# Three attention stages rebuilt: maxima of two heads per instruction, two rings of PSUM banks, one bank for values

## The edit

- A maximum tile of both heads of a pair goes to two adjacent banks, and one reduction reads both.
- PSUM: four banks in two pairs for what VectorE reads (M: maxima, turned -max, turned outputs, values' projection, output projection), three banks in turn for what ScalarE reads (Sc: scores, turned inputs, q and k projections), one bank for probability x values. Every use of a ring is numbered in the order of its mark.
- Scores, and in the causal attention the mask products, are issued for both heads of a pair in turn. `prob` has 12 tiles in place of 8.
- The casts of q and k to bf16 parts move from ScalarE to GpSimd (but for batch 0). In the causal attention ScalarE takes the four projections with their biases, and GpSimd multiplies with cos and sin; VectorE did both in one pass before.
- The transfers of -max are issued by sync, not ScalarE. Those of k's parts for batch 0 are issued by ScalarE. Transfers and `base` get later marks; marks are in steps now and no longer scaled per stage. `Ks` is filled as 32-bit words.

```diff
-                M, Sc, V, G = flat[:, 0:3, :], flat[:, 3:5, :], flat[:, 5:7, :], flat[:, 7, :]
+                M, Sc, V = flat[:, 0:4, :].rearrange("p (e k) t -> p e k t", e=2), flat[:, 4:7, :], flat[:, 7, :]
...
+                m_at = {("max", g, c): max_at(g, c) for g in range(NGB) for c in range(8)}
+                m_at.update({("neg", g): max_at(g + 1, 0) + 0.6 for g in range(NGB)})
+                m_at.update({("oturn", g): 16 * g + 22.2 for g in range(NGB)})
+                m_at.update({("v", b): begin(b) + 24.2 for b in range(B)})
+                m_at.update({("out", b): 64 * b + 78.2 for b in range(B)})
+                s_at = {("score", n): n - n % 2 + 0.3 + 0.01 * (n % 2) for n in range(64 * B)}
+                s_at.update({("turn", b): begin(b) + 12.7 for b in range(B)})
...
+                m_place = {u: i for i, u in enumerate(sorted(m_at, key=lambda u: m_at[u]))}
+                s_place = {u: i for i, u in enumerate(sorted(s_at, key=lambda u: s_at[u]))}
...
+                def m_free(pe, u):
+                    if m_place[u] >= 2:
+                        pe.wait_ge(S("m_read"), m_place[u] - 1)
+                def s_free(pe, u):
+                    if s_place[u] >= 3:
+                        pe.wait_ge(S("s_read"), s_place[u] - 2)
...
+                def vector_maxima(dve):
+                    for g in range(NGB):
+                        for c in range(8):
+                            u = ("max", g, c)
+                            yield m_mark(u)
+                            m_wait(dve, u)
+                            both = mx[:, g % 2, :].rearrange("p (k c) -> p k c", k=2)
+                            dve.tensor_reduce(both[:, :, c], m_bank(u)[:, :, 0:keys[c % NT]], AX.X,
+                                              ALU.max).then_inc(S("m_read"), 1)
...
+                        gp.tensor_copy(parts[:, 0], q32[:, :, :]).then_inc(S("high_ready"), 1)
...
+                def sync_maxima(sp):
+                    for g in range(NGB):
+                        yield m_mark(("neg", g)) + 0.4
+                        m_done(sp, ("neg", g))
+                        if g:
+                            sp.wait_ge(S("negmax_placed"), 32 * g)
+                        own = 2 * (g % NG)
+                        for par in range(2):
+                            at_row = HALF * par + LAST
+                            sp.dma_start(Qs[at_row:at_row + 1, g // NG % 4, own:own + 2, :],
+                                         negm[8 * par:8 * par + 8, g % 2, :]).then_inc(S("negmax_placed"), 16)
+                def tensor_maxima(pe):
...
+                            m_free(pe, u)
+                            bank, q = m_bank(u), j * P
+                            for par in range(2):
+                                lo = HALF * par
+                                i = pe.matmul(bank[:, par, 0:keys[j]], Qs[lo:lo + LAST, b % 4, pair, q:q + P],
+                                              Ks[lo:lo + LAST, b % 4, pair, 0:keys[j]], start=True, stop=not causal)
+                            if causal:
+                                for par in range(2):
+                                    lo = HALF * par
+                                    pe.matmul(bank[:, par, q:q + HALF], tri_table("maxL0", lo), tri_table("maxR0", lo),
+                                              start=False, stop=False)
...
+                            i.then_inc(S("m_written"), 1)
...
+                def tensor_scores(pe):
+                    for n in range(0, 64 * B, 2):
...
+                        for par in range(2):
+                            u, lo = ("score", n + par), HALF * par
+                            s_free(pe, u)
+                            i = pe.matmul(s_bank(u)[:, q0:T], Ks[lo:lo + HALF, b % 4, pair, kt * P:(kt + 1) * P],
+                                          Qs[lo:lo + HALF, b % 4, pair, q0:T], start=True, stop=not causal)
...
+                def tensor_values(pe):
...
+                            yield 4 * a + 6.5 + half * (0.05 if kt == NT - 1 else 2.0)
...
+                                    if g:
+                                        pe.wait_ge(S("av_taken"), g)
```

More of the change, by code:

```diff
@@ L37 @@
 DEPTH = 28
-LEAD_IN = 110
+LEAD_IN = 104
+DEEP = 12
+ONE_PAIR = 1.0019378662109375
 HALF = P // 2
@@ new lines, in attention_all, with m_bank, s_bank @@
+                s_place = {u: i for i, u in enumerate(sorted(s_at, key=lambda u: s_at[u]))}
+                assert len(set(m_at.values())) == len(m_at) and len(set(s_at.values())) == len(s_at)
+                def m_bank(u):
+                    return M[:, m_place[u] % 2]
+                def s_bank(u):
+                    return Sc[:, s_place[u] % 3, :]
+                def m_free(pe, u):
+                    if m_place[u] >= 2:
+                        pe.wait_ge(S("m_read"), m_place[u] - 1)
@@ L400, in tri_table @@
                     return kb(name)[lo:lo + HALF, :]
[L402 to L413, removed]
@@ L468, in vector_batch @@
                     i.then_inc(S("moments"), 1)
[L469 to L482, removed]
+                    yield m_mark(("v", b))
+                    m_wait(dve, ("v", b))
                     dve.wait_ge(S("vaug_set"), min(b + 1, 3))
@@ L597, in tensor_gated @@
[L597 to L602, removed]
+                        turn(pe, ly, s_bank(("lturn", b))).then_inc(S("s_written"), 1)
+                        yield m_at["logits", b]
@@ L736, in gpsimd_batch @@
                         own = again
-                    yield t + 5.0
+                    yield t + 8.0
                     if b:
-                        gp.wait_ge(S("turned"), b)
+                        s_wait(gp, ("turn", b - 1))
                     for j in range(NT):
@@ L772, in scalar_core @@
                 def scalar_core(act):
-                    for g in range(NGB):
-                        for u in range(16):
-                            n, kt = 16 * g + u, u // GH
-                            yield at(n) + 0.35
-                            if n >= 8 and n % 4 == 0:
-                                act.wait_ge(S("av_done"), n // 4 - 1)
-                            act.wait_ge(S("scored"), n + 1)
-                            act.activation(prob[:, n % 8, first_query[kt]:T], Sc[:, n % 2, first_query[kt]:T],
-                                           ACT.Exp, scale=scale).then_inc(S("exped"), 1)
@@ L783, in scalar_maxima @@
-                def scalar_maxima(act):
-                    for k, (g, m) in enumerate(order):
-                        if m < 16:
-                            continue
-                        yield max_at(g, m) + 1.6
-                        act.wait_ge(S("max_read"), k + 1)
-                        if g:
-                            act.wait_ge(S("negmax_placed"), 32 * g)
-                        own = 2 * (g % NG)
-                        for par in range(2):
-                            at_row = HALF * par + LAST
-                            act.dma_start(Qs[at_row:at_row + 1, g // NG % 4, own:own + 2, :],
-                                          negm[8 * par:8 * par + 8, g % 2, :]).then_inc(S("negmax_placed"), 16)
+                    for n in range(64 * B):
+                        u, kt = ("score", n), n % 16 // GH
+                        yield s_mark(u)
+                        if n >= DEEP and n % 4 == 0:
+                            act.wait_ge(S("av_done"), (n - DEEP) // 4 + 1)
+                        s_wait(act, u)
+                        act.activation(prob[:, n % DEEP, first_query[kt]:T], s_bank(u)[:, first_query[kt]:T],
+                                       ACT.Exp, scale=scale).then_inc(S("s_read"), 1)
@@ L816, in scalar_batch @@
+                    targets = {"q": (q32, 0, bq), "k": (q32, 1, bk)}
                     if swapped:
[L817 to L831 removed]
@@ L832, in scalar_batch @@
-                    yield t + (21.5 if swapped else 16.0)
-                    act.wait_ge(S("rest_ready"), b + 1)
-                    act.activation(parts[:, 1], r32[:, :, :], ACT.Copy).then_inc(S("mid_ready"), 1)
-                    yield at(64 * b + 75)
-                    act.wait_ge(S("o_back"), b + 1)
+                        targets.update(qs=(ro, 0, swapped[2]), ks=(ro, 1, swapped[3]))
+                    for name in names:
+                        to, n, bias = targets[name]
+                        yield s_mark((name, b))
+                        s_wait(act, (name, b))
+                        if name == "q" and b:
+                            act.wait_ge(S("rest_ready"), b)
+                        act.activation(to[:, n, :], s_bank((name, b)), ACT.Identity, bias=bias).then_inc(S("s_read"), 1)
@@ new lines, in scalar_batch @@
+                    if b == 0:
+                        if swapped:
+                            act.wait_ge(S("rotated"), 1)
+                        else:
+                            s_done(act, ("k", 0))
+                        act.activation(parts[:, 0], q32[:, :, :], ACT.Copy).then_inc(S("high_ready"), 1)
```

(124 more changed lines are left out.)

425 lines of the change are left out of this document (180 added, 245 removed).

## The computation

```python
h = layernorm(x)                       # layer 0: a second layernorm, with gamma and beta
q, k, v = h @ Wq + bq, h @ Wk + bk, h @ Wv + bv      # 16 heads of 8
# layer 1: q and k are rotated by cos and sin of the token
s = q @ k.T * 8 ** -0.5                # 512 x 512 for each of 8 x 16 heads
# layer 1: causal mask; layer 3: s[0, -1] = s[-1, 0] = -1e9
o = softmax(s) @ v
x = x + o @ Wo + bo                    # layer 3: no bo
```

## The kernel as it stood

| what | before |
|---|---|
| time, median of 3 | 3156.8 us (3155.18 to 3157.17) |
| span of the profiled execution | 3142.6 us |
| TensorE (PE), share of the span | 2346.1 us, 75% |
| VectorE (DVE) | 2149.6 us, 68% |
| ScalarE (ACT) | 1558.5 us, 50% |
| GpSimd (POOL) | 1147.9 us, 37% |
| reductions for the maxima, L433 | 1536, 880.9 us busy |
| exponentials, L780 | 1536, 776.5 us busy |

### One profiled run, no edit

One profiled execution on the slowest core, in us unless ns is written; L12 is line 12 of the kernel. 1 busy time (PEld: TensorE's weight loads), 2 busy tenths in 40 slices (PEclk: granted clock), 3 DMA queues, 4 the chain that ended last, 5 costly groups with the idle time before them and its releaser, 6 DMA issues. The chain is left out here.

```text
span 3142.6 us, 49400 instructions
## 1 busy us (share of the span) xinstructions
PE 2346.1 (75%) x17438; PEld 1176.4 (37%) x17438; DVE 2149.6 (68%) x4458; ACT 1558.5 (50%) x3005; POOL 1147.9 (37%) x1200
## 2 busy tenths in 40 slices
PE   2999997877488888575656778777526937988896
PEld 1233332545244444354642333333216832233332
DVE  4888895877576666365237889999652247888784
ACT  1677773111155556233336766766312214766675
POOL 3222202434212120133344667776573443223200
PEclk9999998777599999677877988999758967899998
DMA  5111100000111210201760000000017942211110
GB/s 170 40 29 34 29 15 1 1 1 1 31 35 35 40 34 21 61 22 24 254 202 0 0 1 1 0 0 1 6 44 231 303 113 41 45 35 36 31 24 14
DMA packets 132742, 157.55 MB, mean 50 GB/s; under 512 B 20560, under 2 KB 113872, under 8 KB 131888
## 3 DMA queue, kind: packets, MB, share of 16 engines
q1 hardware_dynamic: 122832, 140.44, 17.0%
q0 software_dynamic: 6592, 13.56, 1.2%
q10 hardware_dynamic: 3072, 0.40, 0.1%
HBM read 96.09 MB, written 25.59 MB: 39 GB/s over the span
## 5 line engine op out<-in xcount | busy, mean ns | idle before, releaser
L433 DVE TENSOR_REDUCE a_mx<-banks 128x1 f32<-128x512 f32 (+3 forms) x1536 | 880.9, 617 | 279.6 <-PE banks L909 150.8
L780 ACT ACTIVATE a_prob<-banks 128x512 f32<-128x512 f32 (+3 forms) x1536 | 776.5, 545 | 418.3 <-PE banks L932 193.4
L909 PE MATMUL banks<-a_Ks,a_Qs 63*128 63x512 bf16 (+3 forms) x1536 | 511.4, 378 | 66.7 <-DVE a_mx L433 47.2
L932 PE MATMUL banks<-a_Qs,a_Ks 64*128 64x512 bf16 (+3 forms) x1536 | 520.3, 371 | 50.8 <-ACT a_prob L780 44.7
L960 PE MATMUL banks<-a_prob,a_vaug 128*32 128x256 f32 (+2 forms) x5632 | 453.1, 395 | 1.0 <-ACT a_prob L780 0.9
L2094 POOL TENSOR_TENSOR m_hc<-m_h,m_cs 128x512 f32<-128x512 f32 x256 | 332.2, 1319 | 131.8 <-DVE m_h L1959 129.0
L1959 DVE TENSOR_TENSOR_SCAN m_h<-banks,m_u 128x512 f32<-128x512 f32 x256 | 301.3, 1211 | 21.1 <-issue 21.1
L2242 PE MATMUL banks<-m_hc,kc 128*128 128x512 f32 x512 | 292.2, 655 | 9.6 <-DVE m_yf L2076 8.5
L909 PEld LDWEIGHTS banks<-a_Ks,a_Qs 63*128 63x128 bf16 x1536 | 128.5, 95 | 439.7 <-DVE a_mx L433 232.3
L2150 ACT ACTIVATE banks<-m_dt,acoef 128x512 f32<-128x512 f32 x256 | 174.9, 688 | 137.4 <-DVE m_h L1959 136.5
L932 PEld LDWEIGHTS banks<-a_Qs,a_Ks 64*128 64x128 bf16 x1536 | 138.3, 93 | 178.9 <-ACT a_prob L780 138.7
(11 more groups left out here) (411 smaller groups left out, 4518.8 us busy)
## 6 DMA issues: line engine op xcount, KB each, us to landing
c_wbuf<-in_w2e SPq DMA_DIRECT2D x71, 512.0 KB, 4.1
b_wbuf<-in_w1e SPq DMA_DIRECT2D x39, 578.0 KB, 4.3
a_Ks<-a_parts SPq DMA_DIRECT2D x288, 64.0 KB
a_Qs<-a_parts SPq DMA_DIRECT2D x288, 64.0 KB
rows_in<-in_unused SPq DMA_DIRECT2D x1, 4579.5 KB, 16.9
c_yb<-rows_in SPq DMA_DIRECT2D x71, 64.5 KB, 4.3
a_mixed_in<-rows_back SPq DMA_DIRECT2D x16, 256.0 KB, 3.8
a_Qs<-a_negm ACTq DMA_DIRECT2D x192, 2.0 KB
```

What stands on the lines that cost most here:

```text
L433: dve.tensor_reduce(mx[:, g % 2, col:col + 1], M[:, k % 3, 0:keys[j]], AX.X, ALU.max).then_inc(S("max_read"), 1)
L780: act.activation(prob[:, n % 8, first_query[kt]:T], Sc[:, n % 2, first_query[kt]:T], ACT.Exp, scale=scale).then_inc(S("exped"), 1)
L909: i = pe.matmul(M[:, k % 3, 0:keys[j]], Qs[lo:lo + LAST, b % 4, pair, j * P:(j + 1) * P], Ks[lo:lo + LAST, b % 4, pair, 0:keys[j]], start= ...
L932: i = pe.matmul(Sc[:, n % 2, q0:T], Ks[lo:lo + HALF, b % 4, pair, kt * P:(kt + 1) * P], Qs[lo:lo + HALF, b % 4, pair, q0:T], start=True, s ...
```

## Forecast, written ahead of the run

It took VectorE as busiest in the unmasked attentions and waits among three engines as the causal limit. Gains of 27 + 27 + 60 = 114 us from 3156.8 gave 3043 us, 8 times in 10 between 2960 and 3115 us.

## Timing with the edit

Faster: a run takes 3.0% less time than it did.

The kernel takes 3061.0 us (median of 4, 3059.45 to 3062.32) where the kernel before takes 3157.0 us: a ratio of 0.9697, 95% interval 0.9681 to 0.9712, 96 us less.

The account below looks back on a forecast made before the run.

Parts of the forecast that it names:

- VectorE's fixed cost: All attentions: two heads per reduction save 0.153 us for each of 768 pairs, 117 us of VectorE, 39 us per attention.
- the busiest engine of both unmasked attentions: First and last attention: VectorE works 69.92 and 67.13 of 80 us, with ScalarE some ten us behind.
- 27 us each: First and last attention: about 0.7 of the 39 us saved on VectorE shows on the path.
- the two terms: The gains forecast for the first and the last attention, 27 us each, from merged reductions.
- Fill and drain: Left as they are in the forecast, with no gain counted.
- a gain of 60 us by fewer waits: Causal attention: waits for reductions (91.6 us) and masked scores (135.4 us) shrink, giving back about 60 us.
- half as many hand-overs of the maxima: Causal attention: one hand-over per pair of heads, part of the about 60 us, with no size of its own.
- mask products that alternate between two heads: Causal attention: mask products alternate between the array's two halves, part of the about 60 us, no size of its own.
- less work for VectorE: Causal attention: 39 us from merged reductions and 24 us from four passes a batch given up, counted within the 60.
- Pool and the sync queue are off the path: Pool and sync take ScalarE's casts and the issue of -max transfers; both called off the path, no cost counted.
- Casts off ScalarE: ScalarE sheds casts to Pool; no gain of its own was counted for this.
- The strongest counter-case: Unmasked attentions: TensorE stands at maxima pairs still being reduced, 205 us against 117 saved, about 3245 us; slower 0.10.

## Review

### Why the prediction was right in sum and wrong in its parts

Forecast was 3043 us, 114 less than before; measured were 3061.0 us, 96 less.

**The main cause.** The largest part of the 96 us hangs on the ring of PSUM banks over which TensorE hands scores to ScalarE. It has three banks now where it had two, and scores are issued for two heads in turn, while the ring of the maxima, read by VectorE, went from three banks to four. With the transfers of -max (each query's negated maximum, copied into the stack of q) issued by ScalarE the changed kernel takes 3028.8 us; with one score bank unused and scores issued one head at a time it took 3143.5, only 17 us less than the kernel before on the same chip, and with all three banks and single issue 3058.9. So the bank is worth some 85 us there and the pairing some 26 to 30. This is not the bank's worth in the kernel before, since the changed ring also carries the turned inputs and the q and k projections.

TensorE runs one fixed order for both readers, and a score that waits for a bank also holds back the maxima behind it, and the other way round. The bank must therefore not come from the other ring: in the kernel before, a bank moved from the maxima to the scores made it 3214.2 us, for the wait of TensorE's weight loads for exponentials fell from 138.7 to 13.1 us and that for reductions rose from 236.8 to 494.8. The change could feed both rings since it gave up the second bank of the values and the bank of the projections. It lowers the first of these waits to 44.7 us and the second to 202.6, in sum from 375.5 to 247.3. What the fourth bank of the maxima is worth by itself was not measured.

**VectorE's fixed cost was the largest mechanism forecast, and it is a side effect.** The step said that one instruction per pair saves 153 ns, 117 us in all, of which 0.7 shows on the path in the two unmasked attentions. The 153 ns come from durations read one by one (286 ns for 128 elements, 686 for 512), and these durations overlap. The reductions of the whole kernel were busy for 880.9 us before and 809.9 after, 71 us less or 92 ns a pair. Back to back, the overlap is larger: in the first attention the changed kernel's 256 pair reductions are busy for 301.3 us, and split into 512 single ones for 316.3 us, 59 ns a pair. The Trainium skill (Vector Engine (DVE) Microarchitecture Reference, Measured stream behaviour on trn2) puts the fixed cost at about 75 ns per instruction after queue overlap. By that figure 768 instructions fewer would save an estimated 58 us. The 59 ns a pair in the first attention's trace are near it, and the 71 us measured lie between 58 and the 117 forecast. Nor was VectorE the limit: with one reduction per head the changed kernel took 3076.6 us, 16 more, and in the kernel before, 76 ns off each reduction of two attentions gained 14 us: in the first attention the reductions were busy for 32.7 us less, and VectorE idled 24.1 us more before them. The prediction called VectorE the busiest engine of both unmasked attentions; in the first, TensorE's row stands higher (75.32 of 80 us for 69.92). A VectorE busy for 87% of a stretch was waiting in turn, not full.

**The unmasked attentions: sum roughly right, reason wrong.** Forecast were 27 us each, all by merged reductions; from first to last exponential the two attentions shrank by 20 and 32 us. Of that the merged reductions carry 6 and 4 us, as one reduction per head in the changed kernel showed, and single stages are known to some 5 us only. That the two terms came near is luck. Fill and drain were left as they are in the forecast; from the first reduction to the first exponential the three attentions became 15 us shorter in sum.

**The causal attention: the kind of gain was right, its means only in part, and much of it was lost again.** Forecast was a gain of 60 us by fewer waits, through half as many hand-overs of the maxima, mask products that alternate between two heads, and less work for VectorE. With -max issued by ScalarE the gain is 56 us (403.9 to 347.9), and exponentials wait 84.6 us for masked scores where they waited 135.4; the changed kernel has 21 (403.9 to 383.2), or 30 with the shorter run-up to its first exponential. Of those 56 us, 13 go when scores and their mask products are issued one head at a time (361.0), and 20 more when one score bank is left unused (380.9). The forecast does not name that bank. One reduction per head cost nothing there (382.1 for 383.2); the halved hand-overs were not tried alone.

**"Pool and the sync queue are off the path": for sync that step failed.** Sync issues in order. Among the 24 transfers of a batch's bf16 parts of q and k it now issues two pairs of -max, which takes 2.7 us and up to 1.8 us of waiting for a -max not yet computed. It needed some 25 us from the first of the 24 to the last, and 21 to 23 with -max on ScalarE. VectorE idled 5.3 us at a change of batch, 36.5 us over seven. With the transfers of -max back on ScalarE the kernel took 3028.8 us, 32 less. When the parts were put ahead of -max instead, the gap shrank to 0.6 us, the scores waited up to 7 us for -max, and the kernel stayed at 3057.7. The Trainium skill (Trainium Kernel Development and Optimization, Key Constraints) says that issuing DMAs from several engines concurrently "only saves the sequencer's issue time". The trace agrees in the main: 2.7 of the at most 4.5 us that -max took from the queue are issue, about 0.7 us each; the rest is waiting in the queue.

**Casts off ScalarE, counted at nothing, are worth some 13 to 17 us**: back on ScalarE, 3046.2 for 3028.8 us (the kernel before took 4 us longer on the chip of the first than on that of the second), although ScalarE is busy for less than 80% of any attention window shown.

**The strongest counter-case did not happen.** It was that TensorE would stand at a pair of maxima banks still being reduced, about 3245 us. But the wait of TensorE's loads for reductions fell, from 236.8 to 202.6 us.

The parts measured singly do not add up to the whole, as each run changes what the other engines wait for. Not tried: the twelve probability tiles, the single value bank by itself, the four passes taken off VectorE, the new marks of transfers and projections, fewer banks for the maxima in the changed kernel, and three banks for each ring in the kernel before.

### What to carry to other kernels

When one engine in a fixed order feeds two readers, count the banks of each hand-over ring before the nanoseconds of the readers. Judge a division by its waits for both readers together, and take a further bank from a buffer outside both rings. Read the fixed cost of an instruction from the union of busy times of back-to-back instructions, not from single durations. A transfer costs those behind it in its issuing queue its issue time and its wait, so keep short ones off a queue of others that have a deadline; here, moving their order within the queue only moved the wait.

### What the runs showed of the hardware

- Reductions out of PSUM overlap with their neighbours: 512 of 682 ns each, 349 us in sum, were busy for 316.3 us.
- A transfer took 0.6 to 0.7 us of the sync queue to issue (1.27 to 1.39 us for two); the 24 of a batch took 21 to 23 us with the waits between them.
- Code that no change touched took 405 us in one execution and 417 us in another at granted clocks of 0.75 and 0.73 of full speed, which is a mean over stretches at its two levels, 1.2 and 2.4 GHz; the spans of the two profiles differ by 82 us where the medians differ by 96.
